# Query blocks blanked on ScalarE, wide values filled between the keys, first row maxima ahead of the last preparations

### What is the reference?

```python
x = x + xattn0(layernorm(x), ctx)            # 16 heads of 64, with 128 memory keys
x = x + 0.5 * (silu(layernorm(x) @ w1 + b1) @ w2 + b2)   # feed-forward, 512 wide, in the kernel in 4 chunks
# second cross-attention: 16 heads of 8
q = (layernorm(x) @ Wq + bq).reshape(B, Lq, 16, 8)
k, v = split(ctx @ Wkv + bkv)
attn = softmax(einsum('bqhd,bkhd->bhqk', q, k) / sqrt(8))
x = x + einsum('bhqk,bkhd->bqhd', attn, v).reshape(B, Lq, 128) @ Wo + bo
x = x + experts_and_shared(x)                # top 2 of 8 experts, 512 wide, and a shared part, 1,024 wide
```

### Which lines change?

The query blocks are no longer blanked by a DMA fill but by two ScalarE copies of zeros, one for each batch of the pair, among the feed-forward's silus, with a semaphore of their own. The fill of `v_wide` stands between the keys of the first batch and those of the second and has a semaphore of its own, on which GpSimd waits alone before it copies the values. VectorE takes the first four row maxima and splits them before `prepare(2)`; `prepare(3)` moves into the first unit pair of the second attention. A one-column Exp is put on ScalarE before the last copy ahead of the shift.

```diff
--- before.py
+++ after.py
@@ -227,6 +227,7 @@
         front = ExitStack()
         wq = keep("wq", [P, 2, HD], F32R)
         touched = keep("f_touched", [P, 1])
+        m.touched = touched
         wk = sb("wk", [P, 2, HD], F32R)
         wv = sb("wv", [P, 2, HD], F32R)
         wo = sb("wo", [P, MT, D])
@@ -1172,10 +1173,11 @@
     m.q_blocks = keep("s_q_blocks", [P, 2, G, 4, P], F32R)
     m.v_wide = keep("s_v_wide", [P, 2, 2, H, 32])
     m.blank = stack.enter_context(nc.semaphore("s_blank"))
+    m.v_blank = stack.enter_context(nc.semaphore("s_v_blank"))
     m.keys_in = [[stack.enter_context(nc.semaphore(f"s_keys_in{parity}{b}")) for b in range(2)] for parity in range(2)]
 
-    def fill(sp, dst, src):
-        sp.dma_start(dst, src.rearrange("p (t d) -> p t d", t=1).to_broadcast([P, dst.shape[1], P])).then_inc(m.blank, 16)
+    def fill(sp, dst, src, filled):
+        sp.dma_start(dst, src.rearrange("p (t d) -> p t d", t=1).to_broadcast([P, dst.shape[1], P])).then_inc(filled, 16)
 
     def place_keys(sp, parity, b, batch):
         S, DH = P, 8
@@ -1186,12 +1188,11 @@
             sp.dma_start(m.k_blocks[rows, b, :, j, :].bitcast(F32), m.k1T[rows, :, keys].bitcast(F32)).then_inc(m.keys_in[parity][b], 16)
 
     def blank_blocks(sp):
-        fill(sp, m.k_blocks[:].bitcast(F32).rearrange("p b g j s -> p (b g j) s"), m.zeros[:, 0:P])
+        fill(sp, m.k_blocks[:].bitcast(F32).rearrange("p b g j s -> p (b g j) s"), m.zeros[:, 0:P], m.blank)
         sp.wait_ge(m.blank, 16)
         place_keys(sp, 0, 0, 0)
+        fill(sp, m.v_wide[:].rearrange("p a b h (x d) -> p (a b h x d)", d=32).rearrange("p (t d) -> p t d", d=P), m.ones[:], m.v_blank)
         place_keys(sp, 0, 1, 1)
-        fill(sp, m.q_blocks[:].bitcast(F32).rearrange("p b g j s -> p (b g j) s"), m.zeros[:, 0:P])
-        fill(sp, m.v_wide[:].rearrange("p a b h (x d) -> p (a b h x d)", d=32).rearrange("p (t d) -> p t d", d=P), m.ones[:])
 
     m.blank_blocks, m.place_keys = blank_blocks, place_keys
 
@@ -1235,7 +1236,7 @@
         xs_ready, misc_full, misc_done, hi_ready = sem("s_xs_ready"), sem("s_misc_full"), sem("s_misc_done"), sem("s_hi_ready")
         scores_full, max_ready, parts_ready = sem("s_scores_full"), sem("s_max_ready"), sem("s_parts_ready")
         shift_full, shift_ready, shifted_full, probs_ready = sem("s_shift_full"), sem("s_shift_ready"), sem("s_shifted_full"), sem("s_probs_ready")
-        shift_blank = sem("s_shift_blank")
+        shift_blank, q_blank = sem("s_shift_blank"), sem("s_q_blank")
         values_full, values_copied, rows_full = sem("s_values_full"), sem("s_values_copied"), sem("s_rows_full")
         values_read, chained, v_ready = sem("s_values_read"), sem("s_chained"), sem("s_v_ready")
 
@@ -1313,11 +1314,11 @@
                             place_queries(1 - c.parity, b)
 
                 pool.memset(shift[:], 0.0).then_inc(shift_blank, 1)
-                pool.wait_ge(blank, 48)
+                pool.wait_ge(m.v_blank, 16)
                 place_values(0, 0, 0, 0)
                 place_values(0, 1, 1, 0)
                 pool.wait_ge(misc_done, 3)
-                pool.wait_ge(blank, 48)
+                pool.wait_ge(q_blank, 2)
                 place_queries(0, 0)
                 place_queries(0, 1)
 
@@ -1530,15 +1531,22 @@
                     at_least(act, rows_full, batch)
                     act.copy(oT[:], psO[:]).then_inc(values_copied, 1)
 
+                def blank_queries(b):
+                    act.copy(q_blocks[:, b].rearrange("p g j s -> p (g j) s"),
+                             m.zeros[:, 0:P].rearrange("p (t d) -> p t d", t=1).to_broadcast([P, 4 * G, P])).then_inc(q_blank, 1)
+
                 silu(0)
                 silu(1)
                 scale_h(2)
+                blank_queries(0)
                 silu(2)
                 scale_h(3)
+                blank_queries(1)
                 hi_x(0)
                 silu(3)
                 hi_q(1, 0)
                 hi_q(2, 1)
+                act.activation(m.touched[:], m.cols[:, 0:1], ACT.Exp)
                 hi_x(3)
                 copy_shift(0, 0)
 
@@ -1651,13 +1659,12 @@
                 lo_q(1, 0, 0, 2)
                 lo_q(2, 1, 0, 3)
                 normalise(1)
-                prepare(2)
                 for u in range(AHEAD):
                     row_max(u, 0, u)
                 split_maxima(0, 0)
+                prepare(2)
+                lo_x(3, 4)
                 ff_residual(2)
-                lo_x(3, 4)
-                prepare(3)
 
                 def chunk(c):
                     for w in range(UNITS // 2):
@@ -1690,6 +1697,7 @@
                             if w == 3 and c.loads_ahead:
                                 lo_x(c.fill("xt"), c.halved("xt"))
                         if c.first and w == 0:
+                            prepare(3)
                             ff_residual(3)
                             chain.wait()
                         if c.first and w == 1:
```

### What did one profiled run look like?

The page is one execution under the profiler, slowest core; times in us unless marked ns, Lnnn a source line. Parts: engine busy times, 40 slices in busy tenths (PEclk is TensorE's granted clock), DMA queues, the critical chain, the costliest instruction groups (busy, mean ns, idle before and its releaser), DMA issues. The chain is left out here.

```text
span 734.7 us, 15591 instructions
## 1 busy us (share of the span) xinstructions
PE 640.3 (87%) x5538; PEld 535.2 (73%) x5538; DVE 465.1 (63%) x1258; ACT 354.5 (48%) x991; POOL 279.9 (38%) x276
## 2 busy tenths in 40 slices
PE   6698899999999999999679459999967699989995
PEld 6576778878787887888568336666646588878885
DVE  5669777575767758566739658787766733354431
ACT  3355456465656646565536125565532222255531
POOL 3055557343433333344410253534410177006561
PEclk9999999999999999999899779999995799999999
DMA  9220600000000000000005932433311011316321
GB/s 292 66 66 1 97 2 1 7 0 7 0 7 0 7 0 0 0 0 1 1 13 157 285 79 73 106 79 102 81 37 42 4 53 32 77 48 160 52 18 15
DMA packets 54699, 38.02 MB, mean 52 GB/s; under 512 B 4854, under 2 KB 49962, under 8 KB 54653
## 3 DMA queue, kind: packets, MB, share of 16 engines
q1 hardware_dynamic: 46924, 28.67, 14.5%
q0 software_dynamic: 7152, 7.51, 5.3%
q10 hardware_dynamic: 576, 1.25, 0.5%
HBM read 16.56 MB, written 6.38 MB: 31 GB/s over the span
## 5 line engine op out<-in xcount | busy, mean ns | idle before, releaser
L379 POOL TENSOR_TENSOR probs<-probs,rec 128x1024 f32<-128x1024 f32 x64 | 121.3, 1896 | 217.9 <-DVE rec L855 217.9
L465 ACT ACTIVATE probs<-psS,nmx 128x256 f32<-128x256 f32 x256 | 118.2, 481 | 3.3 <-DVE nmx L846 3.3
L2270 DVE TENSOR_TENSOR m_a<-m_s,m_psU 128x256 f32<-128x256 f32 (+1 forms) x96 | 42.4, 443 | 63.8 <-ACT m_s L2085 63.7
L2085 ACT ACTIVATE m_s<-m_psG 128x256 f32<-128x256 f32 (+1 forms) x96 | 38.5, 402 | 83.3 <-PE m_psU L1978 83.2
L846 DVE TENSOR_REDUCE nmx<-psS 128x4 f32<-128x1024 f32 x64 | 77.6, 1214 | 1.1 <-PE psS L616 1.1
L616 PE MATMUL psS<-k,q 64*128 64x256 f32 x512 | 72.5, 402 | 3.4 <-ACT probs L465 3.4
L627 PE MATMUL psT<-ident,probs 128*128 128x128 f32 x512 | 68.2, 277 | 0.0
L475 ACT COPY probs<-psT 128x512 f32<-128x512 f32 x64 | 37.5, 586 | 55.8 <-PE psT L627 53.1
L453 ACT ACTIVATE q<-psM,cols 128x256 f32<-128x256 f32 x64 | 26.9, 472 | 73.5 <-PE psM L552 73.4
L643 PE MATMUL psM<-probs,v 128*64 128x128 f32 x512 | 53.9, 287 | 8.3 <-DVE probs L851 4.6
L627 PEld LDWEIGHTS psT<-ident,probs 128*128 128x128 f32 x512 | 59.0, 143 | 0.8 <-issue 0.5
(11 more groups left out here) (295 smaller groups left out, 1648.4 us busy)
## 6 DMA issues: line engine op xcount, KB each, us to landing
s_kc<-k1T SPq DMA_DIRECT2D x16, 256.0 KB
s_k_blocks<-k1T SPq DMA_DIRECT2D x64, 48.0 KB
s_q_blocks<-wq POOLq DMA_DIRECT2D x64, 48.0 KB, 2.4
s_k_blocks<-zeros SPq DMA_DIRECT2D x1, 2048.0 KB, 10.0
s_q_blocks<-zeros SPq DMA_DIRECT2D x1, 2048.0 KB, 9.8
sgu_raw<-in_L_ffn_rg SPq DMA_DIRECT2D x8, 256.0 KB, 3.4
sgu_raw<-in_L_ffn_ru SPq DMA_DIRECT2D x8, 256.0 KB, 4.0
rd<-in_L_ffn_rd SPq DMA_DIRECT2D x8, 256.0 KB, 4.3
```

Source lines behind the costliest of these rows:

```text
L379: pool.tensor_tensor(part, part, rec[:, unit % 2, :].rearrange("p (h k) -> p h k", k=1).to_broadcast([P, 4, 256]), ALU.mult).then_inc(prob ...
L465: last = act.activation(pr[:, slot, r, i, :], psS[:, unit, r, 256 * i:256 * i + 256], ACT.Exp, bias=nmx[:, unit, h:h + 1], accum_out=total ...
L2085: act.activation(s[:, k % 2, 0:n], psG[:, k % 2, 0:n], ACT.Silu).then_inc(s_ready, 1)
L2270: dve.tensor_tensor(dst, s[:, k % 2, 0:n], psU[:, k % 2, 0:n], ALU.mult).then_inc(a_ready, 1)
```

### How long did it take before?

| | before |
|---|---|
| median of three runs | 737.82 us |
| profiled execution, its own time | 736.46 us |
| its span | 734.7 us |
| TensorE busy | 640.3 us (87%) |
| VectorE busy | 465.1 us (63%) |
| ScalarE busy | 354.5 us (48%) |
| GpSimd busy | 279.9 us (38%) |
| mean granted TensorE clock | 0.954 |

### Did it help?

New time over old: 0.9895, so faster.

The changed kernel takes 731.03 us (median of four runs, 727.36 to 732.67) against 738.29 us (737.06 to 739.39) before: a ratio of 0.9895, 95% interval 0.9854 to 0.9937. That is 7.3 us, where 12.5 us was forecast. The profiled execution has a span of 729.7 us at a mean granted clock of 0.953.

What follows compares the result with a forecast made beforehand. The prediction took one chain of transfers to bound the stage between feed-forward and second attention. Gains of 13.4 and 2 us, less 2.6 and 0.3, made 12.5 us, so 725.3 us, range 722.0 to 729.5.

Steps and rivals of the forecast that it cites:

- The long wait would shrink, with the scores starting at about 413 us: Ahead of the second attention: TensorE's 14.52 us wait shrinks, shifted scores start at about 413 instead of 426.42, gaining 13.4 us.
- the upper bound of 414.2 that the forecast had for the queries' landing: Query transfers ahead of the shifted scores: issued from 405.5, the first four land between 410.3 and 414.2 us.
- Two blanks on ScalarE would push the silus by at most 0.3 us: Feed-forward on ScalarE: each 2,048-column blank, set in a 2.55 us gap, delays the silus by at most 0.3 us.
- The moved preparation would cost its own 2.6 us: VectorE's first chunk of second attention: chunk 3's preparation, formerly under the wait, gives back 2.6 us.
- No other cost on VectorE: VectorE in second attention: the sum charged only chunk 3's moved preparation, 2.6 us, and nothing else.
- TensorE's clock would win 2 us: TensorE behind the idle stretch: 5.6 us at a granted clock of 0.54 would run at full clock, winning about 2 us.

### Why the kernel gained 7.3 us and not 12.5

**The main cause.** The change cuts a wait of TensorE for the query blocks from 14.5 to 3.0 us, and the first shifted scores start 12.0 us earlier (414.42 us instead of 426.42). But the long wait was not empty. VectorE's preparation of the last feed-forward chunk (2.6 us) lay under it, and so did the larger part of GpSimd's split of two experts' weights (7.5 us), with VectorE idle. Now both run while VectorE has work to do for the start of the second attention, where it sets the pace, and the first pair of batches (from the first Exp to the ninth) takes 24.95 us instead of 19.05. So 5.9 of the 12.5 us that the first Exp had gained are given back, and 6.8 us of lead are left at the last Exp of the attention, near the 7.3 us by which the medians differ. With the split written by ScalarE copies and the moved preparation left out, the first pair took 18.6 us and the lead at its end was 12.2 us.

Point by point:

1. *The long wait would shrink, with the scores starting at about 413 us: right, 1.4 us too early.* They started at 414.42, just beyond the upper bound of 414.2 that the forecast had for the queries' landing. The eight query transfers landed in a median of 6.6 us, against 6.0 before: the expert loads had moved forward as well (issued between 403.9 and 407.5 us) and ran beside them again.
2. *Two blanks on ScalarE would push the silus by at most 0.3 us: right.* They took 1.90 us each, the next silus started at 392.29 us instead of 392.02, and behind each blank ScalarE waited for TensorE again (1.04 and 0.42 us). With 0.3 us at most for each, the sum should have had up to 0.6 us here; it had 0.3, and none is seen to be lost.
3. *The moved preparation would cost its own 2.6 us: right in mechanism, low by half a us.* The preparation of the last feed-forward chunk took 2.7 us in its new place; leaving it out made the first pair 3.15 us shorter.
4. *No other cost on VectorE: this is the step that failed.* The sum charged VectorE with the moved preparation alone. The other one, of chunk 2, went from 2.6 to 6.5 us, since GpSimd's split, released earlier, ran beside it. TensorE then waited 1.9 us for inputs that stood behind it in VectorE's order. With the split written by ScalarE copies (the second half of each weight as a plain copy, the difference left out) that preparation took 2.62 us and the ninth Exp came 2.9 us earlier; with the split moved on GpSimd behind the first pair it took 2.63 us too, but the second pair rose from 14.3 to 18.0 us. The weights' loads were the same in these kernels, so the loads are not the cause.
5. *TensorE's clock would win 2 us: wrong in sign.* Before the change TensorE ran 5.6 us at a granted clock of 0.54 behind its idle stretch, then at 1.00, and behind a wait of 3.2 us for the row maxima at 0.71 from 441 to 446.8 us. After it, the clock was 0.64, 0.79 and 0.61 in the three stretches from 414.4 to 441 us: TensorE idled for 3.0 us ahead of the first scores, for 1.9 us behind them and for 5.8 us in one wait for the row maxima, and was at the low level of 1.2 GHz for parts of the time behind these waits. The same 122 matmul records, up to the ninth Exp, took 17.22 us instead of 16.21, at a mean clock of 0.67 instead of 0.79: 1 us lost and not 2 won. How much of that stands on the path was not separated. The waits of 1.9 and 5.8 us, which were none and 3.2 us before, account for 4.5 of the 5.9 us; the other 1.4 us stay open. The clock came back with VectorE's time: with the split on ScalarE and the moved preparation left out it was 0.83 over the same stretch, and the records took 15.46 us.

The sum on record was 13.4 - 2.6 + 2 - 0.3 = 12.5 us. At the end of the attention it measured 12.5 at the first Exp (12.0 of the start, 0.5 of faster first scores) less 5.9 in the first pair plus 0.2 in the rest, 6.8 us.

The Trainium skill, page "SBUF — State Buffer", section "SBUF: two separate sides", describes VectorE and GpSimd as sharing a pair of ports under an exclusive lock: one of them holds it for a whole instruction, if VectorE uses two ports or reads two SBUF tensors, and the other waits. By that rule such operations of VectorE, even short ones, end behind the GpSimd instruction that they meet, and the ones that read a single PSUM tensor are free. The trace agrees: with the split moved behind the first pair, an operation on 8 columns that reads two SBUF tensors took 1.12 us instead of 0.17 beside a GpSimd instruction of 1.27, while row maxima from PSUM kept 0.64 us.

What stays open: the whole times follow the attention only to a few us; the two profiled executions differ by 5.0 us and the medians by 7.3. With the split on ScalarE alone the last Exp came 2.5 us earlier than with the change, but the kernel took 732.56 us. The stretch from the last Exp to the end took 193.6 us before the change and between 194.5 and 198.5 us in the seven profiles with the new fills. All seven show waits of ScalarE for the experts' output transfers (8.1 to 11.7 us in three or four waits; 10.6 us with the change) that the profile before doesn't show, so one execution's chance doesn't explain them; what does was not tried, and there is only one profile before. And whether the new order of VectorE is worth having at all is undecided: with the old order and the new fills the last Exp came 2.6 us earlier in the profile, but the time was 731.43 us, within the spread of the whole change.

### What carries over to other kernels?

Before pricing the removal of a wait, list what other engines do inside it: work that ran there for nothing will run beside the stage that moves up. Where GpSimd works on SBUF, allow for VectorE's instructions that read SBUF beside it to last as long as GpSimd's, small ones above all, and don't expect a gain from moving that work to another stretch where VectorE is as busy. When a gain is to be read that is smaller than the spread of the whole time, measure the stretch between two fixed instructions in the profile.

### What did the runs show of the hardware?

- VectorE beside GpSimd: a 128x16 operation took 1.20 us instead of 0.18, a 128x8 one 1.12 instead of 0.17, a 128x512 addition of two SBUF tensors 1.64 instead of 0.69. GpSimd's own 128x512 subtractions took up to 1.71 us there instead of 1.26. Eight ScalarE copies into the same weights (4.26 us) left VectorE's addition at 0.69.
- A ScalarE copy of broadcast zeros over 2,048 columns took 1.90 us, 0.93 ns a column.
- TensorE's granted clock was 0.61 in a stretch in which it was busy for 8.45 of 9 us, behind one in which it was busy for 2.24 of 8 us.
